# Convolution layers of a graph network: three of eight source columns gathered by one-hot products on TensorE instead of two

### Which function is being tuned?

```python
def _sconv(x, src, dst, basis, wi, W, R, b):
    z = jnp.einsum('nc,kco->nko', x, W)             # W: 64 x 32 x 32
    for s in range(8):
        msg = msg + basis[:, s, None] * z[src, wi[:, s]]
    agg = jax.ops.segment_sum(msg, dst, num_segments=n)
    cnt = jax.ops.segment_sum(ones, dst, num_segments=n)
    return agg / jnp.clip(cnt, 1.0)[:, None] + x @ R + b
x = _bn(_leaky(_sconv(...)) + x, g, be)              # three times, the last without _leaky
```

### What does the change do?

PEC goes from 2 to 3: TensorE forms three of the eight columns of a group, and Pool gathers five. All tiles with PEC in their shape grow by half: the broadcast numbers, the one-hots, the candidates, the selector. To make room, `sel_i` and `lo_g` move into buffers that exist already, `chosen` and `lo_row` move within `comb`, and the two `aggS` buffers of the scan are now the two `window` buffers of the attention layers.

```diff
-PEC = 2
+PEC = 3
...
 COLS = (0, R - 1, R - PEC, R - PEC, R - PEC, R - 1)
...
-        sel = sb("sel", [H, 2, P]); sel_i = sb("sel_i", [H, 2, P], I32)
+        sel = sb("sel", [H, 2, P]); sel_i = comb[0:H, 2700:2700 + 2 * P].bitcast(I32).rearrange("p (a b) -> p a b", a=2)
...
-        lo_g = wE[0:G, :]; lo_t = prod[0:G, 0:PEC * P]; lo_h = sb("lo_h", [G, PEC * P], HF)
+        lo_g = aT[0][0:G, 0:PEC * P]; lo_t = prod[0:G, 0:PEC * P]; lo_h = sb("lo_h", [G, PEC * P], HF)
         oh = comb[:, 1200:1200 + LO * PEC * 64].bitcast(BF).rearrange("p (k s) -> p k s", k=LO)
-        chosen = comb[:, 1840:1840 + PEC * HI * F]
-        lo_row = [comb[:, 2160 + b * PEC * 64:2160 + (b + 1) * PEC * 64].bitcast(HF) for b in range(RING)]
+        chosen = comb[:, 2160:2160 + PEC * HI * F]
+        lo_row = [comb[:, 2640 + b * PEC * 64:2640 + (b + 1) * PEC * 64].bitcast(HF) for b in range(RING)]
...
-        aggS = [sb(f"aggS{u}", [P, P]) for u in range(2)]
+        aggS = window
```

### Where does the old version spend its time?

One profiled execution on the slowest core, in us unless ns is written; L12 is line 12 of the kernel. 1 busy time (PEld: TensorE's weight loads), 2 busy tenths in 40 slices (PEclk: granted clock), 3 DMA queues, 4 the chain that ended last, 5 costly groups with the idle time before them and its releaser, 6 DMA issues.

```text
span 8635.9 us, 214849 instructions
## 1 busy us (share of the span) xinstructions
PE 6191.6 (72%) x71290; PEld 5213.3 (60%) x71290; DVE 5859.0 (68%) x21602; ACT 2577.0 (30%) x6112; POOL 5753.7 (67%) x6047
## 2 busy tenths in 40 slices
PE   3666656677648866667668887788868888577775
PEld 2666656666546643333357776677757777466664
DVE  8666655555549987777756664666646666499996
ACT  0222212222213321111135554455535555111111
POOL 2777767777752217777757776677757777477775
PEclk9655555555658866666678887888878888677776
DMA  1100020000012211111111111111111111111111
GB/s 57 51 2 2 2 25 16 16 16 16 16 37 48 49 52 34 34 34 34 34 21 24 24 24 20 24 24 24 24 20 24 24 24 24 34 32 32 32 32 31
DMA packets 511991, 236.40 MB, mean 27 GB/s; under 512 B 309098, under 2 KB 494116, under 8 KB 508947
## 3 DMA queue, kind: packets, MB, share of 16 engines
q0 software_dynamic: 192864, 104.07, 8.4%
q1 hardware_dynamic: 319064, 131.57, 6.3%
HBM read 164.46 MB, written 70.65 MB: 27 GB/s over the span
## 4 chain that ended last, share of the span: by engine, by line
POOL 55%; issue 26%; DVE 6%; PE 6%; DMA 4%; ACT 1%; POOLq 1%; DVEq 0%; SPq 0%; ACTq 0%
POOL rows L635 40%; POOL d_sorted L610 7%; POOL d_slots L610 7%; DMA d_sorted<-row_st,pos_st 3%; PE bank L1488 2%; POOL comb L645 1%; DVE conv L1098 1%; DVE conv L688 1%; PE bank L1494 1%; DMA same<-d_same 0%; PE bank L1649 0%; PE bank L1651 0%; DVE conv L691 0%; PE bank L1564 0%; DVE runmax L1115 0%
## 5 line engine op out<-in xcount | busy, mean ns | idle before, releaser
L635 POOL DMA_INDIRECT rows<-d_tab,idx_st x3936 | 3734.0, 949 | 1485.3 <-issue 1198.0
L1791 ACT ACTIVATE conv<-bank 128x512 f32<-128x512 f32 x1476 | 1373.3, 1084 | 956.3 <-PE bank L1588 895.2
L1610 PE MATMUL bank<-comb 128*128 128x160 bf16 x11160 | 1090.0, 271 | 222.1 <-DVE comb L1281 196.7
L610 POOL DMA_INDIRECT d_sorted<-row_st,pos_st x984 | 943.3, 959 | 341.6 <-issue 307.8
L1610 PEld LDWEIGHTS bank<-comb 128*128 128x128 bf16 x11160 | 1006.0, 116 | 270.5 <-DVE comb L1281 227.7
L1287 DVE TENSOR_TENSOR conv<-rows,bank 128x1024 f32<-128x1024 f32 x369 | 450.5, 1221 | 950.6 <-DMA rows<-d_tab,idx_st 950.5
L610 POOL DMA_INDIRECT d_slots<-pay_st,pos_st x784 | 757.8, 967 | 251.2 <-issue 249.9
L1588 PE MATMUL bank<-fill,conv 32*128 32x64 f32 x23616 | 759.4, 277 | 210.7 <-DVE conv L1287 157.6
L1588 PEld LDWEIGHTS bank<-fill,conv 32*128 32x128 f32 x23616 | 710.5, 189 | 238.3 <-issue 213.6
L1419 PE MATMUL bank<-conv 128*128 128x25 f32 x3536 | 853.3, 367 | 0.0
L1419 PEld LDWEIGHTS bank<-conv 128*128 128x128 f32 x3536 | 815.2, 300 | 0.0
(11 more groups left out here) (315 smaller groups left out, 11312.3 us busy)
## 6 DMA issues: line engine op xcount, KB each, us to landing
rows<-d_tab,idx_st POOLq DMA_INDIRECT x3936
comb<-d_lo SPq DMA_DIRECT2D x372, 64.0 KB
d_sorted<-comb SPq DMA_DIRECT2D x16, 1107.0 KB
rows<-d_sorted SPq DMA_DIRECT2D x123, 144.0 KB, 2.2
d_blk<-conv SPq DMA_DIRECT2D x246, 66.0 KB
d_sorted<-row_st,pos_st POOLq DMA_INDIRECT x984, 2.1
d_slots<-pay_st,pos_st POOLq DMA_INDIRECT x784, 2.1
comb<-d_lo_a SPq DMA_DIRECT2D x248, 32.0 KB
```

What stands on the lines that cost most here:

```text
L610: pool.indirect_dma_start(out=D["sorted" if k else "slots0"], out_offset=bass.IndirectOffsetOnAxis(ap=pos_st[u][:, j:j + 1], axis=0), in_= ...
L635: pool.indirect_dma_start(out=rows[b][:, r * f:(r + 1) * f], out_offset=None, in_=D[f"tab{l}"], in_offset=bass.IndirectOffsetOnAxis(ap=idx ...
L1610: last = mm(spread_x[:, j, :, :], oh[:, k, j * P:(j + 1) * P], xparts[:, part, :, :].rearrange("p (a k) f -> p k a f", k=LO)[:, k, :, :], ...
L1791: last = cp(view[:, i, :, :, :], bank[4 + i][:, :].rearrange("p (j b k) -> p j b k", j=R, k=16), ACT.Copy)
```

### What were the times without the change?

| | before |
|---|---|
| time, median of 3 | 8632.86 us |
| profiled execution, its own time / its span | 8637.68 / 8635.9 us |
| PE (matmul) busy | 6191.6 us, 72% |
| DVE (VectorE) busy | 5859.0 us, 68% |
| ACT (ScalarE) busy | 2577.0 us, 30% |
| POOL (GpSimd) busy | 5753.7 us, 67% |
| mean granted TensorE clock | 0.718 of full speed |
| convolution layers, first to last gathering matmul | 4414.5 to 7357.3 us |

### What was predicted before the run?

The prediction took TensorE to become the bound in the convolution layers, its clock deciding: 6.9 us a group, 0.6 us x 369 = 220 us less, with some 3 us more preparation. It predicted 8415 us, between 8300 and 8600.

### Did it help?

New time over old: 0.9703, so faster.

The kernel with the change takes 8376.21 us, the median of 4 runs (8370.35 to 8382.81), against 8632.94 us before in the same series: a ratio of 0.9703, 95% interval 0.9686 to 0.9720, 257 us less. The profiled execution has a span of 8378.2 us. What stands ahead of the convolution layers kept its time: their first gathering matmul starts at 4414.7 us (4414.5 before). The last starts at 7101.8 us instead of 7357.3, so the stretch is 256 us shorter, and that is nearly the whole gain; what stands behind it is 2 us shorter (1276.4 us after 1278.6).

What follows compares the result with a forecast made beforehand.

Steps and rivals of the forecast that it cites:

- Pool's gathers bounded the kernel before: Convolution layers, 369 groups: six gathers of 1.25 us, 7.5 us a group; one fewer saves at most 461 us.
- The new bound is TensorE with VectorE in alternation: Convolution groups: VectorE's run of about 3.3 us alternates with gathering matmuls of 3.4 us, a loop of 6.7 us.
- TensorE's work: Convolution groups: 5.6 us at full clock before plus 1.1 us for 15 more matmuls, 6.7 us, above Pool's 6.25.
- The clock: TensorE's granted clock in the convolution layers rises from 0.87 to about 0.97, giving 6.9 us a group, 220 us less.
- The reason given: Convolution layers: dips to half clock (0.65) come from the wait for gathered rows, which the change shortens.
- The sign that the prediction read: Convolution layers: dips to half clock come right behind a slice with TensorE busy only 2.5 of 4 us.
- The 3 us more of preparation ahead of the first layer: Ahead of layer 1 of the convolution layers: some 3 us more of preparation.
- The way to a slower kernel: Convolution layers: clock keeps 0.87, TensorE needs 7.7 us a group, kernel takes 8710 us; slower given 0.10.
- The shared buffers added no wait: Buffers shared to make room for the change: they add no wait that the prediction could see.

### Why was the prediction right, and what it mis-sized?

The kernel became 257 us faster because Pool's six gathers, 7.48 us in each of the 369 groups of blocks, had set the pace, and with one of them gone a group takes 6.73 us. It gained 257 us and not the 459 us that a gather is worth because TensorE's own work is now 6.51 us a group, and its alternation with VectorE adds the other 0.22.

**Pool's gathers bounded the kernel before: right.** The prediction put a gather at 1.25 us a group, 461 us over 369 groups. With the gather taken away and nothing in its place the kernel took 8182.7 us against 8641.6 us beside it, 459 us less.

**The new bound is TensorE with VectorE in alternation: right.** The prediction had 6.7 us a group, both as TensorE's work at full clock and as the loop of VectorE's run (3.3 us) and a burst of gathering matmuls (3.4 us). Measured: groups of 6.73 us, VectorE's run 3.36 us, a burst of 45 matmuls in 3.29 us, TensorE busy 97.5% of the stretch, VectorE waiting 0.94 us a group for the burst, Pool's rows no longer waited for. With the third column formed by one matmul in place of fifteen, and VectorE's wider work kept, the kernel took 8193.5 us, 11 us above the kernel without the gather: the matmuls are the price, and VectorE's added work costs almost nothing where the burst is short. Behind the full burst it does count. With VectorE's scan moved out of its run between the bursts the kernel took 8303.0 us, 6.51 us a group, with no idle time of TensorE: 0.22 us of the 6.73 was that alternation, and 6.51 us is TensorE's own work.

**TensorE's work: 0.2 us too high.** The prediction summed it to 6.7 us from 5.6 us before the change and 1.1 us for the 15 matmuls. The 15 matmuls measured 1.04 us (a burst of 3.29 us in place of 2.25), which leaves 5.47 us of the 6.51. The 5.6 came from the busy time times the mean granted clock of the stretch, 0.87. But TensorE is busier in the dips than outside them, and weighted by its busy time the clock of those 800 us is 0.86, which gives 5.5 us.

**The clock: right in direction, too cautious in size; this is the term that missed most.** The prediction let the granted clock rise from 0.87 to 0.97 and so came to 6.9 us a group, 0.6 x 369 = 220 us less. It rose to 1.00 in all three layers, but for their first groups, and a group took 6.73 us, which is 0.75 x 369 = 277 us less by the steady state alone. The reason given, that the dips come from the wait for gathered rows, is borne out in part: with one gather fewer and no matmul added the clock was 0.97 in the stretch where it had been 0.88. But with the added matmuls and all six gathers, and the wait for rows back, it was 0.95. So either of the two raises it most of the way, and only with both was it 1.00. The sign that the prediction read, a dip right behind a slice with TensorE busy 2.5 of 4 us, doesn't single the dips out: from 5710 to 5714 us of the kernel before TensorE was busy 2.51 of 4 us, and the clock of the next 4 us was 1.00. The Trainium skill, "TensorE: Matmul & The Clock Gate", section "HAM oscillation — how this bites in real kernels", describes a loop in which waits for DMA data of some 3 to 5 us between bursts of matmuls bring the clock down again and again. The trace agrees that waits for data go with the dips, but not in their length: from 4500 to 5170 us of the kernel before, where the clock kept dipping, TensorE was never idle for more than 1.33 us at a time.

**The gain was 256 us in the stretch, not 277.** The difference of some 21 us, 7 a layer, lies at the start of the layers, which the prediction left out. In the kernel before, the first eight groups of a layer took 55.3 to 55.7 us where eight steady ones take 60.0, so it lost a head start of about 4 us a layer; that these are the groups whose rows the ring of buffers holds ready is likely, but wasn't tested. In the changed kernel they took 56.1 to 58.9 us where eight steady ones take 53.9, about 3 us a layer more: TensorE comes to a layer at half clock (0.52 from 4410 to 4420 us), and the first two bursts of the first layer took 5.65 and 4.72 us, the steady ones 3.29.

So the predicted 8415 us is 39 us above the 8376 measured, and partly by luck that near: the groups were over-priced by some 57 us, and the starts of the layers, at 21 us, work against that. The 3 us more of preparation ahead of the first layer didn't show; it was 0.2 us (4414.7 us after 4414.5 before).

**The way to a slower kernel** was a clock that stays at 0.87, 7.7 us a group and 8710 us. It needed TensorE to go on waiting, and little is left that it waits for: VectorE's multiply of the gathered rows had 9 us of idle time before it in 700 us instead of 279 in 800, and TensorE stood idle 17 of 700 us. Even with the sixth gather kept beside the added matmuls the clock was 0.95 and the kernel took 8667 us.

**The shared buffers added no wait: right as far as the trace shows.** The stretches ahead of and behind the convolution layers kept their length (4414.5 and 4414.7 us up to the first gathering matmul; 1278.6 and 1276.4 us behind the last), and in the stretch 5400 to 6100 us the waits of TensorE, VectorE and Pool that have any size are those named so far (17 us of TensorE for VectorE's product, 98 us of VectorE for the burst, 65 us of Pool for a new index list). The buffers weren't tried alone.

### What carries over to other kernels?

When work is moved off the engine that sets the pace, compare its new floor with that of the engine that takes the work, in the same stretch: here 6.24 us of Pool against 6.5 us of TensorE, so the second engine's floor, not the first one's, gave the result. If two engines hand a buffer to and fro, sum the run between the hand-overs too, and take out of it what nobody waits for: a scan of 0.47 us moved behind the hand-over gave 0.9%. And where TensorE's clock dips, its busy time in the dips overstates its work at full clock, and the clock itself can change: here a shorter wait alone brought it from 0.88 to 0.97, and with the added matmuls to 1.00.

### What did the runs show of the hardware?

The granted clock of TensorE was 0.87 to 0.88 in stretches of the kernel before in which TensorE was busy 85% and never idle for long (1.33 us at most from 4500 to 5170 us). In the changed kernel, busy 97.5%, it was 1.00 in every layer once the first groups were past. So short waits that come in every group went with dips to half clock, and the dips ended with the waits. Here are such waits in the kernel before (TensorE stood idle 1.12 us ahead of the outer products), the gathering matmuls behind them, and the clock of the stretch in which these started, the last column but two:

```profile
5696.10 2.47 PE L1588 MATMUL bank<-fill,conv 32*128 32x64 f32 x64 [1.12 <-DVE conv L1287]
5698.86 4.18 PE L1610 MATMUL bank<-comb 128*128 128x160 bf16 x30 [0.29 <-DVE comb L1281]
```

```profile
5698.00:5702.00 4.00, 3.71 (x36) 3.52 (x33) 1.53 (x4) 3.29 (x4) 3.09 (x4) 0.50 0.16 24
```

Thirty matmuls in 4.18 us are 139 ns each; at full clock they took 2.25 us, 75 ns each.

An indirect gather's time on Pool isn't constant. In the changed kernel, from 4500 to 5200 us, 71 of 522 gathers of the same 128 rows took more than 1.0 us, 1.04 us on average, and the others 0.94 us, so that the mean went from 945 to 957 ns:

```profile
5712.37 0.94 POOL L635 DMA_INDIRECT rows<-d_tab,idx_st  x1 [0.30 <-issue]
5713.62 1.04 POOL L635 DMA_INDIRECT rows<-d_tab,idx_st  x1 [0.30 <-issue]
```

The long ones go with one kind of VectorE instruction, the comparisons that form the one-hots (L1257, here 5712.88 to 5714.30 us): all 71 were among the 203 that ran beside such comparisons for 0.15 us or more, and of the 319 gathers that ran beside them for less or not at all, not one took over 1.0 us. The same holds in the same stretch of every other kernel measured here. VectorE's busy share by itself doesn't explain it: in the kernel with the third column's fourteen matmuls left out it was higher (606 us of 700 against 588) and the mean gather was shorter (951 ns). The Trainium skill, "GPSIMD Engine Reference", section "1. Specifications", says that GpSimd shares its SBUF interfaces with VectorE and contends with its instructions in a 2-port performance mode or with two SBUF inputs. The trace agrees that certain VectorE instructions lengthen a gather, by 0.1 us; that these comparisons run in such a mode no run here shows.
